# Gates made block by block in PSUM and masked from there while GpSimd scatters cells

**Profiler page.** How to read it: one execution, slowest core, us unless ns; L and a number is a source line. 1 busy time by engine, 2 the same in 40 slices (tenths; PEclk the granted TensorE clock), 3 DMA queues, 4 the chain that set the end, 5 groups by cost and what they waited for, 6 DMA issues and landing times. The chain is left out here.

```text
span 7428.7 us, 119305 instructions
## 1 busy us (share of the span) xinstructions
PE 5531.2 (74%) x30113; PEld 4164.3 (56%) x30113; DVE 4744.4 (64%) x20422; ACT 2112.8 (28%) x5508; POOL 5115.5 (69%) x5173
## 2 busy tenths in 40 slices
PE   4564457767777777777776777779899897988887
PEld 3432234456666646666655666566566665766765
DVE  7974445846666736666646666664554555888887
ACT  1033342311111321111221111153333332545544
POOL 5778886377777567777657777737567473777774
PEclk7677788878888878888878888889999997898898
DMA  9422234367777557777657777757566673222222
GB/s 306 125 72 65 65 74 86 85 178 210 207 211 208 167 173 207 208 209 209 185 154 207 209 208 208 206 148 209 173 201 194 187 208 99 57 56 56 56 56 53
DMA packets 911596, 1151.21 MB, mean 155 GB/s; under 512 B 143137, under 2 KB 676193, under 8 KB 911009
## 3 DMA queue, kind: packets, MB, share of 16 engines
q1 hardware_dynamic: 689200, 673.54, 30.2%
q0 software_dynamic: 202464, 461.07, 23.1%
q10 hardware_dynamic: 19346, 9.66, 0.5%
HBM read 882.09 MB, written 261.74 MB: 154 GB/s over the span
## 5 line engine op out<-in xcount | busy, mean ns | idle before, releaser
L486 POOL DMA_INDIRECT G<-table_kv,idx x2496 | 2381.6, 954 | 938.8 <-issue 739.7
L1559 DVE SCALAR_TENSOR_TENSOR sums<-ramp,place,bank 128x128 f32<-128x128 f32 x2496 | 718.3, 343 | 1197.5 <-PE bank L1506 1078.8
L1497 PE MATMUL bank<-ident,G 128*128 128x128 f32 x2496 | 655.3, 338 | 728.8 <-DMA G<-table_kv,idx 721.4
L1944 POOL DMA_INDIRECT G<-table_h,src_idx x864 | 823.5, 953 | 483.8 <-issue 258.8
L1478 ACT COPY slab<-bank 128x512 f32<-128x512 f32 x624 | 364.4, 584 | 2491.3 <-PE bank L1497 2491.1
L486 POOL DMA_INDIRECT G<-table_h,idx x832 | 827.7, 995 | 302.2 <-issue 234.1
L1506 PE MATMUL bank<-qT,slab 128*128 x4992 | 913.9, 340 | 105.5 <-issue 86.1
L1497 PEld LDWEIGHTS bank<-ident,G 128*128 128x128 f32 x2496 | 386.5, 165 | 954.2 <-DMA G<-table_kv,idx 905.4
L1506 PEld LDWEIGHTS bank<-qT,slab 128*128 128x128 f32 x4992 | 799.8, 244 | 207.4 <-issue 206.9
L533 PE MATMUL bank<-OH,sums 128*128 128x128 f32 x4992 | 853.4, 326 | 71.5 <-DVE sums L522 39.1
L533 PEld LDWEIGHTS bank<-OH,sums 128*128 128x128 f32 x4992 | 767.8, 235 | 107.0 <-DVE OH L513 91.1
(11 more groups left out here) (340 smaller groups left out, 8806.6 us busy)
## 6 DMA issues: line engine op xcount, KB each, us to landing
stash<-G SPq DMA_DIRECT2D x312, 512.0 KB
sums<-stash SPq DMA_DIRECT2D x624, 256.0 KB
sums<-adjacency SPq DMA_DIRECT2D x294, 522.5 KB
adjacency<-same SPq DMA_DIRECT2D x49, 1184.0 KB
same<-adjacency SPq DMA_DIRECT2D x90, 522.5 KB
G<-table_kv,idx POOLq DMA_INDIRECT x2496
sums<-adjacency SPq DMA_DIRECT2D x48, 408.0 KB
table_kv<-G SPq DMA_DIRECT2D x72, 256.0 KB, 3.2
```

The source lines that it names most:

```text
L486: pool.indirect_dma_start(G[:, s, 0:width], None, tab, bass.IndirectOffsetOnAxis(ap=idx[:, s:s + 1], axis=0)).then_inc(c_gather[s].sem, 16)
L1497: ins = pe.transpose(bank[q % 2][:, (s % QUAD) * P:(s % QUAD + 1) * P], G[:, s, 0:D], ident[:])
L1559: ins = dve.scalar_tensor_tensor(scratch[:, s % QUAD, :], ramp[:], place[:, bass.ds(t * SLOTS + s, 1)], bank[2 + q % 2][:, (s % QUAD) * P: ...
L1944: pool.indirect_dma_start(G[:, s, 0:D], None, table[l], bass.IndirectOffsetOnAxis(ap=src_idx[:, DENSE + t:DENSE + t + 1], axis=0)).then_in ...
```

**Old kernel.**

| what | value |
| --- | --- |
| time, median of 3 | 7430.27 us (7419.7 to 7434.76) |
| profiled execution, its time and its span | 7430.52 us, 7428.7 us |
| VectorE, ScalarE, GpSimd busy in the span | 4744.4 us, 2112.8 us, 5115.5 us |
| scatter L867, 544 issues | 657.1 us busy, first at 286.2 us, last at 1106.5 us |
| mask L1090, 118 instructions | first at 436.8 us, last at 1250.6 us |

**Computes.**

```
xs, xd = x[src], x[dst]
att = sigmoid(xs @ W_att[:d] + xd @ W_att[d:] + b_att)
messages = (xs @ W_msg + b_msg) * att
aggregated = segment_sum(messages, dst, num_nodes)
...
```

**Patch.** It holds for steps `n < TAIL`. ScalarE writes the gates of one block (418 or 272 columns) into one of four PSUM banks, and VectorE multiplies that block from PSUM by the counts in SBUF into the SBUF buffer; so a step has five masks (or six) where it had one, each with a semaphore of its own. ScalarE then waits for its bank's mask four blocks back, and VectorE for the product two steps back. The all-ones operand of `tiles_up_to` and the ramp of `dst_parts` are copied once into free columns of two PSUM banks and read from there. Steps from `TAIL` on stay as they were.

```diff
+        GATES_TO = [0]
+        for c, part in STEP_OF[:TAIL]:
+            GATES_TO.append(GATES_TO[-1] + (blocks_of(part, EXTRA_BLOCKS) if c in HALVES else blocks_of(part, MASK_BLOCKS))[1])
+        GATE_BANKS = QUADS
+        ones_ps, ramp_ps = bank[EXTRA_BANKS[0]][:, 512 - SLOTS:512], bank[EXTRA_BANKS[1]][:, 512 - P:512]
...
                 def chunk_gates(n, node):
                     b0, nb, width = step_blocks(n)
-                    if n >= 2:
+                    if n >= max(TAIL, 2):
                         act.wait_ge(adj_used.sem, adj_used.at(n - 1))
...
+                    if n < TAIL:
+                        for j in range(nb):
+                            m = GATES_TO[n] + j
+                            if m >= GATE_BANKS:
+                                act.wait_ge(gate_read.sem, gate_read.at(m - GATE_BANKS + 1))
+                            act.activation(bank[m % GATE_BANKS][:, 0:width], dst_b, ACT.Sigmoid, bias=table_rows[:, b0 + j, D:ROW]).then_inc(chunk_gate.sem, 1)
+                        return
...
                 def mask(n):
...
+                    if n < TAIL:
+                        if n >= 2:
+                            dve.wait_ge(adj_used.sem, adj_used.at(n - 1))
+                        for j in range(nb):
+                            m = GATES_TO[n] + j
+                            dve.wait_ge(chunk_gate.sem, chunk_gate.at(m + 1))
+                            dve.tensor_tensor(part[:, j * width:(j + 1) * width], bank[m % GATE_BANKS][:, 0:width],
+                                              adj_chunk[n % ADJ_IN][:, j * width:(j + 1) * width], ALU.mult).then_inc(gate_read.sem, 1)
+                        return
...
-                    return dve.scalar_tensor_tensor(next(by_turn), next(by_turn), knots[:, 0, j:j + 1], repeated(ones, TURNS, SLOTS),
+                    return dve.scalar_tensor_tensor(next(by_turn), next(by_turn), knots[:, 0, j:j + 1], repeated(ones_ps, TURNS, SLOTS),
...
-                        dst_parts(FIRST_QUADS + n - KNOTS)
+                        dst_parts(FIRST_QUADS + n - KNOTS, ramp_ps)
```

More of the change, by code:

```diff
@@ L240, in build_program @@
         chunk_gate = signal("chunk_gates_ready")
+        gate_read = signal("gates_read")
         masked = signal("gates_masked")
@@ L734, in build_program @@
         TAIL_STEPS = ALL_STEPS + MASK_CHUNKS - TAIL
+        GATES_TO = [0]
[3 more added lines that the diff above has]
+        ones_ps, ramp_ps = bank[EXTRA_BANKS[0]][:, 512 - SLOTS:512], bank[EXTRA_BANKS[1]][:, 512 - P:512]
+        assert HALF_DENSE <= 512 - P
         EARLY_KEYS = {q: q - 4 for q in range(4, FIRST_QUADS - 4)}
@@ L761, in chunk_before, with wait_masked @@
             return c if c not in HALVES and part == MASK_PARTS - 1 else None
+        def wait_masked(engine, n):
+            if n < TAIL:
+                engine.wait_ge(gate_read.sem, gate_read.at(GATES_TO[n + 1]))
+            else:
+                engine.wait_ge(masked.sem, masked.at(n - TAIL + 1))
         def tail_quads(d):
@@ L894, in _ @@
                     if n >= ADJ_IN:
-                        sp.wait_ge(masked.sem, masked.at(n - ADJ_IN + 1))
+                        wait_masked(sp, n - ADJ_IN)
                     sp.dma_start(adj_chunk[n % ADJ_IN][:, 0:nb * width].rearrange("p (b c) -> p b c", c=width),
@@ L933, in _ @@
                 act.wait_ge(b_kept.sem, b_kept.at(1))
+                act.wait_ge(c_added.sem, c_added.at(FIRST_QUADS * QUAD))
                 for n in range(ALL_STEPS):
@@ L994, in masked_product @@
                         pe.wait_ge(b_kept.sem, b_kept.at(1))
-                    pe.wait_ge(masked.sem, masked.at(n + 1))
+                    wait_masked(pe, n)
                     for j in range(nb):
@@ L1047, in after_adds, with dst_parts @@
                         dve.wait_ge(chunk_added.sem, chunk_added.at(adds[1]))
-                def dst_parts(q):
+                def dst_parts(q, ramp=ramp):
                     windows = window_at(DVE, DENSE + q * QUAD, QUAD)
@@ L1086, in mask @@
                     _, nb, width = step_blocks(n)
-                    dve.wait_ge(chunk_gate.sem, chunk_gate.at(n + 1))
                     dve.wait_ge(adj_in[n % ADJ_IN].sem, adj_in[n % ADJ_IN].at(16 * (n // ADJ_IN + 1)))
                     part = masked_part[n % 2][:, 0:nb * width]
+                    if n < TAIL:
+                        if n >= 2:
[6 more added lines that the diff above has]
+                        return
+                    dve.wait_ge(chunk_gate.sem, chunk_gate.at(GATES_TO[TAIL] + n - TAIL + 1))
                     dve.tensor_tensor(part, part, adj_chunk[n % ADJ_IN][:, 0:nb * width], ALU.mult).then_inc(masked.sem, 1)
@@ L1137, in _ @@
                 dve.wait_ge(cells_ready.sem, cells_ready.at(TURNS_DENSE))
+                dve.wait_ge(b_kept.sem, b_kept.at(1))
+                dve.tensor_copy(ones_ps, ones[:, 0:SLOTS])
+                dve.tensor_copy(ramp_ps, ramp[:])
                 then(dve.memset(extra_T[:, DENSE:], 0.0))
+                settled()
                 for n in range(TAIL):
```

**After the run.** Change in run time: -1.7%.

| what | before | after |
| --- | --- | --- |
| time, median of 4 | 7430.9 us | 7299.68 us |
| ratio, 95% interval | | 0.9827 (0.9813 to 0.984) |
| profiled execution, span | 7428.7 us | 7304.5 us |
| scatter busy, 544 issues | 657.1 us | 526.9 us |
| last scatter starts at | 1106.5 us | 979.4 us |

One of the four executions after the change ran at a lower granted clock (0.712, the others 0.845 to 0.848) and took 8844.74 us; the ratio leaves it out, and the other three took 7292.6 to 7306.32 us. By the medians the kernel is about 131 us faster. In the profiled executions the scatter alone is 657.1 - 526.9 = 130.2 us shorter in busy time, at the same count and the same idle time between issues.

What follows compares the result with a forecast made beforehand. The prediction took GpSimd's scatter to set the pace: 434 scatters at 1.27 us take 551 us in place of 678, 127 us less, minus some 5 us for catching up and copies, giving 7308 us, between 7285 and 7345.

Steps and rivals of the forecast that it cites:

- The main cause: GpSimd's scatter sets the pace; VectorE instructions reading two large SBUF operands hold its issues by about 2 us.
- The pace of the scatter: Scatters behind 430 us go at about 1.27 us each: 434 take 551 us in place of 678, 127 us less.
- the late gathers and the last chunk: At the end of the stage, these follow the scatter and move up with it.
- some 5 us for catching up: Taken off the gain for the last chunk catching up and the added copies.
- a step of five masks: On VectorE beside ScalarE's gates (5 x 0.63 = 3.2 us), a step needs no more than its present 4.5 us.
- The cost on VectorE: Five block masks take about 5 x 0.58 = 2.9 us in place of 2.34 us, by the 418-column add from PSUM.
- the knots and the destination parts: VectorE instructions that, like the masks, read two large SBUF operands; the change leaves each one SBUF tensor.
- The rival: 49 ScalarE-VectorE handshakes a chunk make steps 6 us or more; masks end the stage, about 7470 us; slower 0.03.

**Why the prediction was right.**

**The main cause.** GpSimd's scatter stands on the path that sets the end of the stage, and the masks on VectorE, which read two SBUF operands, held its issues. In the kernel before, 99 scatters started under a mask and each ended 0.84 or 0.85 us after that mask's end, whatever it had waited; they lost 130.1 us. The change moved one of the two operands of the masks, the knots (`tiles_up_to`) and the destination parts to PSUM: the mean scatter fell from 1208 to 969 ns, the longest from 2966 to 1008, and 544 of them became 130 us shorter in sum, beside 131 us of the kernel by its medians. With the masks' operand alone put back in SBUF, the scatter lost 35 us again (the kernel took 7337.21 us), and with the ones and the ramp alone put back 17 us (7320.97 us).

The Trainium skill, "SBUF — State Buffer", section "Who interferes with whom", says that a VectorE instruction with two SBUF inputs contends with a GpSimd instruction that reads SBUF, and one with at most one SBUF input outside the two-port modes does not. The trace agrees on both sides: a scatter, which takes its cells and counts from SBUF, lasts 2.17 us beside a mask with two and 0.97 us beside one with one.

**The pace of the scatter.** The prediction put it at 1.27 us and the gain at 127 us, from 434 scatters counted behind 430 us. That count adds up windows that each count a scatter on their border; one window over the whole stretch has 431, which by the same sum gives 131 us. The pace came out at 79 in 100 us, 1.27 us, and the last scatter started 127.1 us earlier; from the first start to the last the scatter took 691.5 us in place of 820.3, 128.8 us less.

**The rest follows.** The prediction said that the late gathers and the last chunk move up with the scatter, less some 5 us for catching up. The last late gather started 126.6 us earlier, 0.5 us less than the last scatter, so hardly anything was lost. This allowance was the term that was mis-sized: a step of five masks now starts every 3.51 us, where 4.5 us was allowed, and the last masks before the final chunk end about 5 us behind the scatter without delaying the gathers.

**The cost on VectorE.** The prediction priced a block's mask at 0.58 us, by an add that reads PSUM, and five of them at 2.9 us. One took 584 ns, but five took 2.60 us, since each starts some 0.5 us after the one before. PSUM is not what the blocks cost: with both operands in SBUF the same 418 columns took 587 ns. Five blocks take longer than the 2.34 us of a whole mask because they are five instructions.

**What it did not separate.** The prediction credited the whole gain to the operand that left SBUF, and counted the cut into blocks as a cost only. Cutting the masks into blocks with everything left in SBUF gained 66 us by itself (7361.77 us), half of the whole: a held scatter gets in when one instruction ends, and is late by some 0.25 us on the mean under a block's mask, where under whole masks it was late by up to 2.0 us. The operands bring the other half, since with the blocks and banks of the change but all operands in SBUF the kernel took 7355.86 us, 56 us above the change by the medians. The forecast time did not depend on this split, as the scatter's pace without any hold was all that it used. No run kept a mask whole with one operand in PSUM. The prediction also named the knots and the destination parts beside the masks; in the kernel before neither held a scatter, and what moving their operands saves shows only once the masks are short or read PSUM.

**The rival.** The prediction's way to end slower was that handshakes between ScalarE and VectorE over four banks make a step 6 us or longer. A step takes 3.51 us, and VectorE's 441 masks of 418 columns waited 0.8 us in all for ScalarE.

**What to carry to other kernels.**

Where GpSimd's issues pace a stage, look at the maximum of their durations and not only at the median: if the long ones line up with VectorE instructions that read two SBUF operands, the price is set by how long one such instruction lasts. Leave one operand in PSUM, above all where another engine has just made it, and the hold is gone; where that is not possible, cutting a long instruction into short ones gave half of the gain here, at 0.26 us more per step on an engine that was not the limit. Count what hangs behind the issues: here nearly every microsecond came through, because loads, products and later gathers all waited for the scatter.

**What the runs showed of the hardware.**

Which of the two started first decided, as far as the trace shows, whether a scatter was held. In the kernel before, all 99 late scatters started at least 0.11 us after the mask that held them. Another 28 had a mask begin beside them, from 0.02 us before their own start to 0.04 us behind it, and kept their 0.97 us; the next scatter then met the same mask and was held. The timeline of GpSimd and of VectorE in the kernel before shows such a pair:

```profile
561.50 0.97 POOL L867 DMA_INDIRECT adjacency<-sums  x1 [0.30 <-issue]
562.77 1.93 POOL L867 DMA_INDIRECT adjacency<-sums  x1 [0.30 <-issue]
```

```profile
561.53 2.34 DVE L1090 TENSOR_TENSOR sums<-sums,same 128x2090 f32<-128x2090 f32 x1 [0.17 <-ACT sums L922]
```

A run of short two-operand instructions usually lets a waiting scatter in at the next boundary: with the masks' operand alone back in SBUF, 136 scatters were late by 0.25 us on the mean. But once such a run held one through all that was left of five masks, for 2.71 us; why is open. The 418-column product costs VectorE the same from PSUM and SBUF (584 ns) as from two SBUF operands (587 ns).
